# Order of SyncE's second-head spreads, the gate row and ScalarE's reciprocal row in an attention + FFN kernel

## The diff under test

SyncE issues the gate row behind the second head's spreads instead of ahead of W1, and before these spreads it waits until the reciprocal row of the current pair's first head has landed (`ld_r`). ScalarE issues the load of the reciprocal row, in the last unit of each head, ahead of that unit's side jobs (q/k staging, values, the FFN's `hidden_hi`) instead of behind them.

```diff
@@ SyncE, main loop
                     load_wqk(it + 2)
                 if it:
                     load_wu(it)
-                    load_gates(it + 1)
                 if nxt:
                     load_w1(it + 1)
                 if it % 2 and it // 2 + 2 < GROUPS:
                     load_wv(it // 2 + 2)
                 if nxt:
+                    sp.wait_ge(ld_r, 16 * (2 * it + 1))
                     spread(it + 1, 1)
+                if it:
+                    load_gates(it + 1)
@@ ScalarE, main loop
                     if unit + AHEAD < UNITS:
                         exponent(unit + AHEAD)
+                    if unit % QB == 3 and unit < UNITS - 1:
+                        load_recip(unit // QB)
                     for kind, n in aux_jobs(it, u):
                         if kind == "qk":
                             stage_qk(n)
...
                         if kind == "h" and n not in put_off(it, u):
                             hidden_hi(n)
-                    if unit % QB == 3 and unit < UNITS - 1:
-                        load_recip(unit // QB)
```

## The computation

```python
def attn(xn, w_q, w_k, w_v, w_u, b_u):            # 16 heads of 64, n = 1024, emb = 128
    q, k = q * scale, k * scale
    dot = where(causal, einsum('bqhd,bkhd->bhqk', q, k), -inf)
    att = softmax(dot)
    return einsum('bhqk,bkhd->bqhd', att, v).reshape(bs, n, h * hd) @ w_u + b_u

def ffn(x, ...):                                   # 8 experts, hidden 512, the best 2 by the router's softmax
    full = [relu(xn @ W1[e] + b1[e]) @ W2[e] + b2[e] for e in range(8)]
    return x + sum(scores[..., None] * (full[idx] - c[idx] + c_total))

xn = layernorm(x)
x = x + attn(xn, ...) + ffn(xn, ...)
```

## Baseline

| | before |
|---|---|
| time, median of 3 | 239.5 us (239.06 to 240.99) |
| profiled execution | 238.23 us |
| its span, slowest core (core 2) | 236.4 us |
| spans of the 8 cores | 229.5 to 236.4 us |
| granted TensorE clock, core 2 | 0.988 |
| busy: PE, DVE, ACT, POOL | 92%, 78%, 72%, 74% |
| chain that ended last: PE, ACT, POOL, issue, DVE, DMA, SPq | 45%, 14%, 10%, 10%, 7%, 6%, 4% |

### One profiled run, no edit

How to read it: one execution, slowest core, us unless ns; L and a number is a source line. 1 busy time by engine, 2 the same in 40 slices (tenths; PEclk the granted TensorE clock), 3 DMA queues, 4 the chain that set the end, 5 groups by cost and what they waited for, 6 DMA issues and landing times.

```text
span 236.4 us, 4114 instructions; the slowest of 8 cores (229.5 to 236.4 us)
## 1 busy us (share of the span) xinstructions
PE 217.9 (92%) x1250; PEld 183.1 (77%) x1250; DVE 183.4 (78%) x390; ACT 171.1 (72%) x361; POOL 174.1 (74%) x235
## 2 busy tenths in 40 slices
PE   7899889999989999999979998999899985999983
PEld 6587769877768877888668878888788965888882
DVE  2888899779857778698857978798849976598954
ACT  2587999669944997678945997688858894399621
POOL 8567829998688969898689959996899676427400
PEclk9999999999999999999999999999999999799998
DMA  5385099347792287717892289419861798020211
GB/s 138 89 199 116 5 186 229 57 132 142 150 209 56 64 179 161 179 44 158 90 262 49 80 193 225 86 47 195 192 149 44 144 218 173 20 73 9 83 44 44
DMA packets 17397, 29.05 MB, mean 123 GB/s; under 512 B 2300, under 2 KB 7136, under 8 KB 17376
## 3 DMA queue, kind: packets, MB, share of 16 engines
q1 hardware_dynamic: 14944, 24.57, 47.4%
q10 hardware_dynamic: 2432, 4.23, 7.0%
HBM read 14.32 MB, written 0.31 MB: 62 GB/s over the span
## 4 chain that ended last, share of the span: by engine, by line
PE 45%; ACT 14%; POOL 10%; issue 10%; DVE 7%; DMA 6%; SPq 4%; ACTq 1%; DVEq 0%; POOLq 0%
PE ps L1035 12%; PE ps L1002 7%; PE ps L1015 6%; PE ps L956 5%; DMA k_c<-k_hi 4%; PE ps L958 4%; PE ps L957 4%; ACT pT_hi L626 4%; ACT prb L615 4%; ACT h_st L591 3%; SPq L350 2%; POOL k_lo L502 2%; DVE pT_lo L793 2%; ACT hid_hi L597 2%; PE ps L1045 1%
## 5 line engine op out<-in xcount | busy, mean ns | idle before, releaser
L782 DVE CUSTOM_DVE_ANT_0 prb<-ps,mask 128x1024 f32<-128x1024 f32 (+1 forms) x64 | 52.2, 817 | 14.5 <-PE ps L1002 14.0
L615 ACT ACTIVATE prb<-prb,nmax 128x1024 f32<-128x1024 f32 (+1 forms) x64 | 53.0, 828 | 13.8 <-DVE nmax L782 12.9
L793 DVE TENSOR_TENSOR pT_lo<-ps,pT_hi 128x256 fp32r<-128x256 f32 (+1 forms) x96 | 54.3, 592 | 11.0 <-ACT pT_hi L626 10.1
L626 ACT ACTIVATE pT_hi<-ps 128x256 fp32r<-128x256 f32 (+1 forms) x96 | 47.8, 515 | 19.5 <-PE ps L1015 19.1
L1015 PE MATMUL ps<-ident,prb 128*128 128x128 f32 x320 | 48.1, 274 | 1.8 <-DVE vv L774 1.1
L1015 PEld LDWEIGHTS ps<-ident,prb 128*128 128x128 f32 x320 | 38.0, 141 | 9.1 <-DVE vv L774 1.7
L1035 PE MATMUL ps<-pT_hi,vv 128*128 128x256 f32 (+2 forms) x120 | 37.5, 329 | 0.0
L1035 PE MATMUL ps<-pT_lo,vv 128*128 128x256 f32 (+2 forms) x120 | 36.3, 324 | 0.0
L1002 PE MATMUL ps<-k_hi,q_zd 128*128 128x256 f32 (+1 forms) x96 | 29.7, 364 | 1.0 <-DVE nmax L782 0.5
L768 DVE SCALAR_TENSOR_TENSOR hid_lo<-h_st,rb,hid_hi 128x512 fp32r<-128x512 f32 x32 | 29.5, 928 | 0.0
L1002 PE MATMUL ps<-k_c,q_zd 128*128 128x256 f32 (+1 forms) x96 | 29.0, 356 | 0.0
(11 more groups left out here) (149 smaller groups left out, 484.9 us busy)
## 6 DMA issues: line engine op xcount, KB each, us to landing
w_raw<-w SPq DMA_DIRECT2D x16, 256.0 KB, 6.7
q_zd<-q_hi SPq DMA_DIRECT2D x15, 256.0 KB, 3.5
k_c<-k_lo SPq DMA_DIRECT2D x15, 256.0 KB, 3.9
k_c<-k_hi SPq DMA_DIRECT2D x15, 256.0 KB, 4.6
r_bc<-recip_rows ACTq DMA_DIRECT2D x15, 256.0 KB, 4.2
g_bc<-gate_rows SPq DMA_DIRECT2D x9, 256.0 KB, 5.4
q_zd<-q_lo SPq DMA_DIRECT2D x16, 128.0 KB, 3.5
wqk_raw<-w_qk SPq DMA_DIRECT2D x8, 128.0 KB, 4.1
```

The costliest lines, as they stand in the source:

```text
L615: nc.scalar.activation(v, v, ACT.Exp, bias=nmax[:, m], scale=-1.0, accum_out=rsum[:, head % 4, slot:slot + 1]).then_inc(exp_done, 1)
L626: nc.scalar.activation(pT_view(pT_hi[head % 2], unit, c), chunk_view(unit, c), ACT.Copy).then_inc(t_hi, 1)
L782: nc.vector.tensor_tensor_reduce(prb[slot_of(unit)][:, :], score_view(unit), mask[:, NK - n:NK], 1.0, MASKED, ALU.add, ALU.min, nmax[:, m] ...
L793: nc.vector.tensor_tensor(pT_view(pT_lo[head % 2], unit, c), chunk_view(unit, c), pT_view(pT_hi[head % 2], unit, c).bitcast(F32), ALU.subt ...
```

## A guess before measuring

The prediction took TensorE, busy 92% of the span, as the bound, so that only its stalls could be won: 239.5 - 4.9 (row stall) + 2.2 (later spreads) = 236.8 us, 234.2 to 240.3 us in 8 of 10 cases.

## Timing with the edit

Slower: a run takes 0.64% more time than it did.

| | before | after |
|---|---|---|
| time, median of 22 runs each | 239.47 us (237.56 to 245.13) | 241.0 us (239.13 to 242.65) |
| ratio after to before | | 1.0064, 95% interval 1.0038 to 1.0089 |
| span of the slowest core in the profiled execution | 236.4 us (core 2) | 239.3 us (core 3) |
| spans of the 8 cores | 229.5 to 236.4 us | 233.8 to 239.3 us |

A forecast was written before the change was run, and what follows sets the result against it.

The forecast's parts named there:

- The stall behind the row goes: At TensorE's expert product, held up by VectorE's products with `r_bc`: nearly all of a 4.9 us stall would go.
- The spreads start 3 to 4 us later: Second head's spreads, waiting for the row: issued later, delay mostly made good by faster landing; 2.2 us charged for early rounds.
- The row has the DMA engines for itself: Reciprocal row's transfer: without spreads and gate row beside it, lands in about 4 us, issued an estimated 1 us earlier.
- It ends slower if GpSimd's splits slip by 3 us in two or three rounds: Losing case at GpSimd's splits: spreads not landing faster, next pair's operands late, about 242 us; slower by over 1%: 0.17.

## Review

### Why the prediction was wrong

The prediction was 236.8 us, faster, with a range of 234.2 to 240.3 us; the kernel takes 241.0 us, 0.64% slower.

The main cause of the loss: ScalarE issues the reciprocal row of the pair's first head while SyncE's load of the next W_qk is still on its way, and the two share the DMA engines. On the slowest core W_qk then lands in a median of 5.7 us instead of 4.1, GpSimd waits 27.7 us for it in all instead of about 16, and GpSimd becomes the engine that sets the end. Over all cores of six profiled kernels (the two, either part alone, and the whole change with one of the two rows put back) W_qk landed in a median of 5.9 us where this row was issued less than 1.8 us behind it, and in 4.1 us where it was issued over 3 us behind. With ScalarE's part of the change alone, the row issued ahead of the side jobs, the kernel took 242.63 us (ratio 1.0168 to the kernel before); with SyncE's part alone, the row issued where it was before, it took 234.42 us (0.9823); with the whole change and the W_qk load issued ahead of the first head's spreads it took 232.53 us (0.9727), and GpSimd's wait for it was 1.0 us.

Point by point:

- *The stall behind the row goes.* Right. VectorE waited 12.4 us for the row's transfer before, and nothing after, and TensorE's stall of 4.9 us at the expert's product is no longer among the listed waits. The row's slowest landing fell from 9.2 to 6.5 us, and to 4.5 us with SyncE's part alone (each on the slowest core). With SyncE's part alone, where this stall is gone too, the kernel took 4 us less, close to the 4.9 us of this term.
- *The spreads start 3 to 4 us later, and most of it is made good because they land faster; 2.2 us are left as the price.* The first half is right, the price was not there. The spreads' last transfer landed in at most 5.2 us, not 10.6, and no wait of GpSimd for `k_c` is left; it had been 1.2 us in all before. With SyncE's part alone the spreads wait for the row just as well, and that run is the faster one.
- *The row has the DMA engines for itself, and is issued one hidden block, an estimated 1 us, earlier, at no price.* This is the step that failed: the sum has no term for what the earlier row slows down. The row did not have the engines for itself, since it met the W_qk load (in the six rounds that load one it landed in 4.7 to 5.9 us on the slowest core, not in about 4); its move was also sized too small, as the distance from the store of the row to its load went from 4.8 to 2.8 us in the round from 83 us on. The price was left out because the prediction asked what the row would no longer collide with (spreads and gate row), and not what it would now collide with. Ahead of W_u and W1 in SyncE's order stands the W_qk load, and in that round the row moved from 3.8 us behind its issue to 1.7 us behind it. The size of the missing term is an estimate from two measured ratios: 1.0064 with the whole change less 0.9823 with SyncE's part alone, or about 6 us.
- *It ends slower if GpSimd's splits slip by 3 us in two or three rounds, at about 242 us.* The splits did slip, and the time was near that; but the spreads were not the reason, since they landed faster.

Why a load that lands 1.6 us later costs so much shows in the loop that it closes. SyncE may issue the spreads only when GpSimd has split q and k, the W_qk load stands behind these four transfers, and GpSimd's next splits wait for it. In one round of the kernel after GpSimd was done at 83.4 us, SyncE issued the spreads from 83.46 us, W_qk at 86.31 us, and GpSimd went on at 93.11 us. The chain of waits of the kernel after from 84 to 94 us:

```profile
87.13 1.28 POOL o L514
88.41 4.65 issue
93.06 0.02 POOLq L430
...
93.11 0.31 POOL wqk_raw L426
```

GpSimd has other work for only part of those 9.7 us, and 4.65 us stay empty, until W_qk has landed. So a late W_qk can lengthen each of the six rounds that load one. Six waits of 2.1 to 4.8 us in the kernel before became six of 3.5 to 6.6 us on the same core, 9.9 us more in all, while its span grew by 5.2 us (234.1 to 239.3 us). Before the change, GpSimd's loop still fitted into the time that TensorE took; TensorE's chain was as long or longer: with only W_qk loaded early in the kernel before nothing was gained, 238.89 us beside 238.6 us. GpSimd's loop had a little slack, and the change used up more than that.

The Trainium skill says, in DMA: Bandwidth & Descriptors, section Queues, rings and completion order: the rings of SyncE and ScalarE lie on the same DMA engines, and each engine "round-robins between the queue rows it has work for". By that rule a row on ScalarE's queue takes its turns from a W_qk load on SyncE's, and the traces agree: the median landing was 5.9 us with the row less than 1.8 us behind W_qk, and 4.1 us with it over 3 us behind.

The Trainium skill also says, in Perfetto Trace Analysis, section Identifying the Most-Contended Engine, to look for the engine with the highest occupancy (for TensorE, by the share of its peak rate that is used and by the busy share of its weight loads) and to optimize it first. This case's measurement differs: after the change, TensorE's weight loads were busy 76% of the span, VectorE 75% and GpSimd 73%, and yet 54% of the chain that ended last lay on GpSimd. With its wait for W_qk taken away its busy time hardly changed (174.1 and 172.3 us), and the kernel took 232.53 us instead of 241.0. The measurement decides: the loop with a transfer in it set the time, not the busiest engine.

### What to carry to other kernels

When a transfer is moved earlier, list what is in flight at its new place, on every queue, and ask who waits for that. A small load inside a closed loop (here an engine's result, then an issue, then a load, then that engine again) deserves an early place in the queue order once the loop sets the time; here, issuing it ahead of four transfers turned a loss of 0.64% into a gain of 2.7%, while the same move in the kernel before, which another stall held up, gained nothing (238.89 us beside 238.6 us). And try the halves of a two-part change apart: SyncE's was worth 1.8% of gain, ScalarE's 1.7% of loss.

### What the runs showed that was not expected

- Keeping the row and the spreads apart shortened the slowest of both: with SyncE's part alone the spreads' last transfer landed in at most 6.0 us instead of 10.6, and the row in at most 4.5 instead of 9.2. The spreads were issued about 4 us later for it (7.9 us behind W_qk instead of 3.6 us in the round at 84 us), and no wait of GpSimd for them followed.
- A 128 KB load (W_qk) was slowed by a 256 KB transfer (the row) issued behind it on the other queue: in one round it landed in 6.7 us with the row 1.7 us behind, and in 4.2 us with the row 3.8 us behind. Being issued first did not protect it.
